# Self-attention: probabilities transposed six steps behind their scores and copied eight, first k piece one step later

### Which function is being tuned?

```python
def attn(x, Wq, bq, Wk, bk, Wv, bv, rel_emb):      # D = 512, H = 16 heads of 32, L = 512
    q, k, v = heads(x @ Wq + bq), heads(x @ Wk + bk), heads(x @ Wv + bv)
    scores = jnp.einsum('bhid,bhjd->bhij', q, k) / jnp.sqrt(jnp.float32(dk))
    attn = jax.nn.softmax(scores + rel_emb[:, rel_idx][None], axis=-1)
    out = jnp.einsum('bhij,bhjd->bhid', attn, v)
    return out.transpose(0, 2, 1, 3).reshape(B, L, D)
x = x + attn(_layernorm(x), ...)
x = x + cross_attention(ctx_1024, _layernorm(x))
x = x + experts(_layernorm(x))
```

### Which lines change?

The transposes of a tile of probabilities are issued one step later in TensorE's order, and so is the copy in VectorE's and ScalarE's order. Since the copies alternate by parity of the tile, VectorE now copies in even steps and ScalarE in odd ones, where it was the other way round. The first of the four k pieces goes from step 1 to step 2, and those behind it from 2 and 3 to 3 and 4; the last stays in step 5.

```diff
-    AHEAD, TURN_LAG, TAKE_LAG = 2, 5, 7
+    AHEAD, TURN_LAG, TAKE_LAG = 2, 6, 8
 
-    K_AT, WEIGH_AT, Q_AT = (1, 2, 3, 5), (8, 9, 10, 11), (12, 13, 14, 15)
+    K_AT, WEIGH_AT, Q_AT = (2, 3, 4, 5), (8, 9, 10, 11), (12, 13, 14, 15)
```

### What does the profiler show before the change?

How to read it: one execution, slowest core, us unless ns; L and a number is a source line. 1 busy time by engine, 2 the same in 40 slices (tenths; PEclk the granted TensorE clock), 3 DMA queues, 4 the chain that set the end, 5 groups by cost and what they waited for, 6 DMA issues and landing times. The chain is left out here.

```text
span 474.0 us, 9477 instructions; the slowest of 8 cores (463.1 to 474.0 us)
## 1 busy us (share of the span) xinstructions
PE 431.2 (91%) x3342; PEld 313.1 (66%) x3342; DVE 293.0 (62%) x632; ACT 294.1 (62%) x810; POOL 101.0 (21%) x116
## 2 busy tenths in 40 slices
PE   7789999989999899999785799999999899999875
PEld 5567885748574757596433567777777556998633
DVE  4685577677767777778648525566763746001494
ACT  2426468687869686888567755666674165333573
POOL 3321100121012101010225422444542321000026
PEclk9899999999999999999997989999999998888877
DMA  7877704864485447580001900600000098603404
GB/s 204 250 178 184 165 0 101 188 173 98 110 191 156 100 101 195 121 257 4 0 5 46 281 8 1 178 2 0 2 2 1 3 294 258 177 1 92 135 25 156
DMA packets 33117, 52.66 MB, mean 111 GB/s; under 512 B 5311, under 2 KB 12607, under 8 KB 33071
## 3 DMA queue, kind: packets, MB, share of 16 engines
q1 hardware_dynamic: 33071, 52.06, 41.8%
HBM read 33.17 MB, written 2.10 MB: 74 GB/s over the span
## 5 line engine op out<-in xcount | busy, mean ns | idle before, releaser
L657 ACT ACTIVATE sa_prob<-sa_prob,sa_top 128x512 f32<-128x512 f32 x128 | 92.1, 721 | 43.1 <-DVE sa_top L559 41.8
L559 DVE CUSTOM_DVE_ANT_0 sa_prob<-sa_ps_s,sa_bias 128x512 f32<-128x512 f32 x128 | 85.6, 686 | 22.5 <-PE sa_ps_s L362 12.4
L372 PEld LDWEIGHTS sa_ps_t<-shared_ident,sa_prob 128*128 128x128 f32 x512 | 59.9, 140 | 37.4 <-ACT sa_prob L657 26.7
L372 PE MATMUL sa_ps_t<-shared_ident,sa_prob 128*128 128x128 f32 x512 | 77.8, 276 | 2.6 <-ACT shared_y L495 2.5
L362 PE MATMUL sa_ps_s<-sa_stack 128*128 128x512 f32 x128 | 60.6, 476 | 2.3 <-DVE sa_top L559 1.7
L1014 PE MATMUL ca_ps_f<-ca_fc_split,ca_oT 128*128 128x512 f32 x192 | 54.1, 419 | 1.2 <-DVE tokens L1141 1.2
L495 DVE COPY shared_y<-sa_ps_t 128x512 f32<-128x512 f32 x62 | 42.7, 689 | 18.1 <-PE sa_ps_t L372 17.8
L1207 ACT ACTIVATE ca_prob<-ca_ps_s,ca_ntop 128x120 f32<-128x120 f32 x128 | 44.7, 367 | 4.8 <-DVE ca_ntop L1113 4.5
L904 POOL TENSOR_TENSOR ca_prob<-ca_prob,ca_rtotal 128x480 f32<-128x480 f32 x32 | 33.6, 1049 | 62.8 <-DVE ca_rtotal L1119 62.8
L332 PE MATMUL sa_ps_m<-early_xT_high,sa_w_parts 128*128 128x512 f32 x128 | 41.0, 402 | 3.3 <-DVE sa_split L532 3.0
L295 POOL TENSOR_TENSOR tokens<-tokens,sa_o 128x512 f32<-128x512 f32 x8 | 10.3, 1283 | 150.5 <-DVEq L576 150.5
(11 more groups left out here) (162 smaller groups left out, 773.9 us busy)
## 6 DMA issues: line engine op xcount, KB each, us to landing
sa_stack<-sa_split SPq DMA_DIRECT2D x128, 128.0 KB, 2.4
shared_y<-in_f SPq DMA_DIRECT2D x32, 256.0 KB, 6.4
sa_bias<-in_skewed SPq DMA_DIRECT2D x16, 448.0 KB, 7.9
late_f<-in_f SPq DMA_DIRECT2D x24, 256.0 KB, 5.1
cross_fc<-in_fc SPq DMA_DIRECT2D x1, 2048.0 KB, 10.1
late_f_last<-in_f SPq DMA_DIRECT2D x8, 256.0 KB, 5.5
out<-tokens SPq DMA_DIRECT2D x16, 128.0 KB, 1.8
tokens<-in_x SPq DMA_DIRECT2D x4, 256.0 KB, 3.3
```

What stands on the lines that cost most here:

```text
L372: tr = nc.tensor.transpose(ps_t[m % 3][:, t * P:(t + 1) * P], prob[:, h % PROBS, t, j * P:(j + 1) * P], ident[:])
L559: nc.vector.tensor_tensor_reduce(prob[:, hh % PROBS, t, :], ps_s[n % 3][:], bias[:, h % BIASES, off:off + L], -1.0, -LOWEST, ALU.add, ALU.min,
L657: nc.scalar.activation(tile, tile, ACT.Exp, bias=top[:, n % (2 * T):n % (2 * T) + 1], scale=-1.0, accum_out=total[:, cc, t, a:a + 1]).then ...
```

### How fast was the old version?

| | before |
|---|---|
| median of 3 runs | 473.87 us (472.85 to 512.78) |
| profiled execution, its own time | 475.76 us |
| its span, slowest core | 474.0 us |
| spans of the 8 cores | 463.1 to 474.0 us |
| TensorE busy (slowest core) | 431.2 us, 91% |
| VectorE busy | 293.0 us, 62% |
| ScalarE busy | 294.1 us, 62% |
| exponentials L657 | 128, 721 ns each |
| bias and maximum L559 | 128, 686 ns each |
| copies L495 | 62 on VectorE at 689 ns, 66 on ScalarE at 571 ns |

### What was expected?

TensorE was taken to bound the self-attention, so only its idle time could move. The terms -2.5 - 0.8 + 1.8 summed to -1.5 us, giving 472.4 us, range 468.5 to 477.0, with 0.95 for within 2%.

### Did it help?

The kernel now needs 1.5% more time.

| | before | after |
|---|---|---|
| median | 474.12 us, 4 runs (472.85 to 512.78) | 479.69 us, 4 runs (479.4 to 509.99) |
| ratio after / before | | 1.0147, 95% interval 1.0114 to 1.0181 |
| profiled execution: span, slowest core | 474.0 us | 477.9 us |
| spans of the 8 cores | 463.1 to 474.0 us | 468.2 to 477.9 us |
| steps of chunks 1 to 6 | 138.0 us | 140.4 us |

The kernel is 1.5% slower, outside the range predicted. The execution of 509.99 us, in which cores 4 to 7 had a mean granted clock of 0.85 to 0.86, and that of 512.78 us are slow ones, left out of the ratio. The last two lines are medians over the 8 cores of the profiled executions: the time from the first bias addition of chunk 1 to the first of chunk 7, and the end of the self-attention, from the start of the last scores to the end of the last transposes.

What follows compares the result with a forecast made beforehand.

Steps and rivals of the forecast that it cites:

- The value pieces' wait: Chunk's last copy moves behind step 7's exponential, value pieces stay in step 8: 0.5 us per late chunk, +1.8 us.
- The rival that gave 479 us: Value pieces wait about 1 us in all 8 chunks, +8 us against -3; no chance of its own given.
- The k piece's wait: First k piece, one step later, finds its bank free of VectorE's q read: 2.5 of 3.0 us come off.
- The transposes' wait: Exponential has a step more before its transposes, which may take half of their 1.7 us wait, 0.8 us.
- Parity: VectorE has no copy any more in the step of the q part; no size given.

### Why was the prediction wrong?

It forecast 472.4 us, a gain of 1.5; the change measured 479.7, a loss. Some words first. The 128 steps of the self-attention, one tile each, fall into 8 chunks of 16; "chunks 1 to 6" are the six between the first and the last. The slowest core of before was held back by a lower TensorE clock late in the kernel, so times are given at full clock: of executions in which every core's mean granted clock was 0.96 or more, or as the median over single cores of which that is true. In such executions the changed kernel took 479.4 to 479.7 us and the kernel before 469.5 to 470.2, on other chips.

The main cause: with a lag longer by one, every copy comes one step later, but its engine goes by the parity of its tile, so VectorE and ScalarE swap their steps and each copy stands behind other work than before. The changed kernel with nothing but the copies dealt out as before (VectorE in odd steps, the last tiles on ScalarE) took 469.7 to 469.8 us at full clock, the same as the kernel before on that chip (469.8 to 470.2). The larger part of the loss is one copy at the end of the self-attention: VectorE's last, of tile 122, moved from step 17 to step 18 after the last chunk's start, and so behind the statistics of the next layer norm, which stand in step 17. The longer lags alone made the median core at full clock 7.0 us longer (472.2 us, 465.2 before); the changed kernel with the statistics moved one step later, behind that copy again, was 2.8 us longer (468.0).

- **The end of the self-attention.** It wasn't in the sum at all, and it was the largest part. VectorE's last copy, of tile 122, moved from before to behind the statistics of the next layer norm. TensorE stood still for 2.8 us; the stretch from the last scores to the last transposes grew from 5.8 to 9.8 us. On five of eight cores the granted clock then fell as well; on the slowest it was 0.50, and the last 32 value matmuls took 5.86 us instead of 3.64. With the statistics one step later the stretch took 6.5 us and the value matmuls took 3.64 us on all cores. The step that failed was to look for losses only inside a regular chunk.
- **The value pieces' wait.** The prediction had the last copy of a chunk move behind the exponential of step 7, which happened, and priced it at 0.5 us in half the 8 chunks, "some 1.8 us" (four times 0.5 is 2.0). It measured 1.15 us in the chunk read, in each of the five chunks between 60 and 190 us of that core about 1 us, and 5.8 us per core between 60 and 235 us, where it had been 1.1. In the chunk read the copy ended at 99.37 us, well before the 100.7 of the prediction; but TensorE was there at 98.57, where it had come to its value pieces at 100.19 before, and started 0.35 us after the copy's end. Both were left out. The fall of the k piece's wait isn't enough to make this one: with the k pieces moved alone it fell by 2.5 us per core, and the value pieces waited 1.1 us as before. The rival that gave 479 us had this wait in every chunk. It met the time by luck: with that copy one step earlier the wait fell from 6.9 to 1.1 us and chunks 1 to 6 got no shorter (141.9 us, 139.9 without), while the scores' wait for VectorE rose from 1.4 to 5.2.
- **The k piece's wait.** It fell as predicted, from 3.0 to 0 us on the core read. That this is a gain of 2.5 us was wrong: with the k pieces moved alone the time was 1.0011 of that before (0.9981 to 1.0041) and chunks 1 to 6 took 138.0 us, as before. The k pieces waited 2.5 us less per core and other pieces 0.8 us more; TensorE's busy time in chunks 1 to 6 rose by 1.1 us. Why it rose is open.
- **The transposes' wait.** Predicted to fall by 0.8 us, it rose, from 1.7 to 2.8 us in the stretch read. The profile puts these waits down to copies on ScalarE, which empty the banks, and the copies stand two steps behind their transposes before and after; only the exponential got a step more.
- **Parity.** The prediction said that VectorE would have no copy in the step of the q part any more, and counted it as a help. It didn't ask where the copies went.

What stays open is the cause within the steps. The swap of the copies at the old lags cost about 1 us on the median core (466.6 us, 465.8 before) and the longer lags with the old dealing nothing, yet both together cost 2.4 us in chunks 1 to 6. VectorE's wait for ScalarE's half of k and q, which it has to follow, doesn't explain it: between 60 and 235 us its median grew from 6.9 us to 8.1 in the changed kernel, but it was 11.9 us with the swap at the old lags, which cost chunks 1 to 6 only 0.4 us, and 15.3 us where the last copy was also put earlier on ScalarE. The longer lags had one gain: the first chunk took 31.0 us where the clock held, and 31.7 before.

### What carries over to other kernels?

When work is dealt out by the parity of an index, a lag longer by one swaps the engines as well; change the lag and the dealing together, or one at a time. Walk the whole order of each in-order engine, its last steps above all, and ask at every seam to the next stage what now stands ahead of what: one copy behind another stage's statistics cost 4.2 us here, all the shifts within the steps 2.8. A wait that a trace names isn't yet time to be won: taking off 2.5 us of one and 5.8 us of another gave nothing here.

### What did the runs show of the hardware?

- A TensorE stretch busy for 2.18 of 5 us was followed by a granted clock of 0.50 (1.2 GHz), and 32 matmuls took 5.86 us instead of 3.64. All eight cores had the same stall of 2.8 us, and three of them kept their clock through transposes and value matmuls alike (1.50 and 3.64 us).
- The first chunk of steps took 32.8 us on cores 0 to 3 of the profiled execution of after, at a granted clock of 0.86 between 40 and 60 us on core 0, and 31.0 us on all cores of the changed kernel with the statistics one step later, at 1.00, though both have the same order of work there. Up to 1.8 us of the changed kernel's time in that execution are thus not the change's.
- Late in the kernel, in pairs of cores, the granted clock was 0.81 in a dense stretch. From 400 to 420 us, core 5 and then core 0 of the kernel before:

```profile
400.00:420.00 20.00, 19.12 (x133) 18.30 (x134) 1.23 (x2) 7.43 (x19) 0.00 (x0) 0.81 0.41 117
```

```profile
400.00:420.00 20.00, 19.12 (x193) 18.19 (x193) 0.39 (x1) 8.06 (x21) 0.00 (x0) 1.00 0.33 107
```

Both were busy for 19.12 of 20 us, with 133 and 193 matmuls. From the first cross-attention scores to the end, cores 4 and 5 took 225.6 and 226.6 us and the other six 217.9 to 219.7. That is as much as the effect under study, so a comparison by the slowest core alone needs the clocks beside it. The Trainium skill, page "TensorE: Matmul & The Clock Gate", section "Seeing it yourself", tells of a third state beside the two levels, 13/16 or 81.2%, that takes a whole die; the clock here agrees with the figure, 0.81, but it came in pairs of cores and left the other pair of the die at 1.00.
